# Query blocks blanked by ScalarE, the mixture's rows normalised inside the last attention chunk, and turns of the unit matrix in three waits of TensorE

**Profiler page.** The page is one execution under the profiler, slowest core; times in us unless marked ns, Lnnn a source line. Parts: engine busy times, 40 slices in busy tenths (PEclk is TensorE's granted clock), DMA queues, the critical chain, the costliest instruction groups (busy, mean ns, idle before and its releaser), DMA issues. The chain is left out here.

```text
span 734.7 us, 15591 instructions
## 1 busy us (share of the span) xinstructions
PE 640.3 (87%) x5538; PEld 535.2 (73%) x5538; DVE 465.1 (63%) x1258; ACT 354.5 (48%) x991; POOL 279.9 (38%) x276
## 2 busy tenths in 40 slices
PE   6698899999999999999679459999967699989995
PEld 6576778878787887888568336666646588878885
DVE  5669777575767758566739658787766733354431
ACT  3355456465656646565536125565532222255531
POOL 3055557343433333344410253534410177006561
PEclk9999999999999999999899779999995799999999
DMA  9220600000000000000005932433311011316321
GB/s 292 66 66 1 97 2 1 7 0 7 0 7 0 7 0 0 0 0 1 1 13 157 285 79 73 106 79 102 81 37 42 4 53 32 77 48 160 52 18 15
DMA packets 54699, 38.02 MB, mean 52 GB/s; under 512 B 4854, under 2 KB 49962, under 8 KB 54653
## 3 DMA queue, kind: packets, MB, share of 16 engines
q1 hardware_dynamic: 46924, 28.67, 14.5%
q0 software_dynamic: 7152, 7.51, 5.3%
q10 hardware_dynamic: 576, 1.25, 0.5%
HBM read 16.56 MB, written 6.38 MB: 31 GB/s over the span
## 5 line engine op out<-in xcount | busy, mean ns | idle before, releaser
L379 POOL TENSOR_TENSOR probs<-probs,rec 128x1024 f32<-128x1024 f32 x64 | 121.3, 1896 | 217.9 <-DVE rec L855 217.9
L465 ACT ACTIVATE probs<-psS,nmx 128x256 f32<-128x256 f32 x256 | 118.2, 481 | 3.3 <-DVE nmx L846 3.3
L2270 DVE TENSOR_TENSOR m_a<-m_s,m_psU 128x256 f32<-128x256 f32 (+1 forms) x96 | 42.4, 443 | 63.8 <-ACT m_s L2085 63.7
L2085 ACT ACTIVATE m_s<-m_psG 128x256 f32<-128x256 f32 (+1 forms) x96 | 38.5, 402 | 83.3 <-PE m_psU L1978 83.2
L846 DVE TENSOR_REDUCE nmx<-psS 128x4 f32<-128x1024 f32 x64 | 77.6, 1214 | 1.1 <-PE psS L616 1.1
L616 PE MATMUL psS<-k,q 64*128 64x256 f32 x512 | 72.5, 402 | 3.4 <-ACT probs L465 3.4
L627 PE MATMUL psT<-ident,probs 128*128 128x128 f32 x512 | 68.2, 277 | 0.0
L475 ACT COPY probs<-psT 128x512 f32<-128x512 f32 x64 | 37.5, 586 | 55.8 <-PE psT L627 53.1
L453 ACT ACTIVATE q<-psM,cols 128x256 f32<-128x256 f32 x64 | 26.9, 472 | 73.5 <-PE psM L552 73.4
L643 PE MATMUL psM<-probs,v 128*64 128x128 f32 x512 | 53.9, 287 | 8.3 <-DVE probs L851 4.6
L627 PEld LDWEIGHTS psT<-ident,probs 128*128 128x128 f32 x512 | 59.0, 143 | 0.8 <-issue 0.5
(11 more groups left out here) (295 smaller groups left out, 1648.4 us busy)
## 6 DMA issues: line engine op xcount, KB each, us to landing
s_kc<-k1T SPq DMA_DIRECT2D x16, 256.0 KB
s_k_blocks<-k1T SPq DMA_DIRECT2D x64, 48.0 KB
s_q_blocks<-wq POOLq DMA_DIRECT2D x64, 48.0 KB, 2.4
s_k_blocks<-zeros SPq DMA_DIRECT2D x1, 2048.0 KB, 10.0
s_q_blocks<-zeros SPq DMA_DIRECT2D x1, 2048.0 KB, 9.8
sgu_raw<-in_L_ffn_rg SPq DMA_DIRECT2D x8, 256.0 KB, 3.4
sgu_raw<-in_L_ffn_ru SPq DMA_DIRECT2D x8, 256.0 KB, 4.0
rd<-in_L_ffn_rd SPq DMA_DIRECT2D x8, 256.0 KB, 4.3
```

What stands on the lines that cost most here:

```text
L379: pool.tensor_tensor(part, part, rec[:, unit % 2, :].rearrange("p (h k) -> p h k", k=1).to_broadcast([P, 4, 256]), ALU.mult).then_inc(prob ...
L465: last = act.activation(pr[:, slot, r, i, :], psS[:, unit, r, 256 * i:256 * i + 256], ACT.Exp, bias=nmx[:, unit, h:h + 1], accum_out=total ...
L2085: act.activation(s[:, k % 2, 0:n], psG[:, k % 2, 0:n], ACT.Silu).then_inc(s_ready, 1)
L2270: dve.tensor_tensor(dst, s[:, k % 2, 0:n], psU[:, k % 2, 0:n], ALU.mult).then_inc(a_ready, 1)
```

**Timings so far.**

| what | value |
|---|---|
| time, median of 3 runs | 737.82 us (737.06 to 739.39) |
| the profiled execution's own time, and its span | 736.46 us, 734.7 us |
| busy share of the span: PE, PEld, DVE, ACT, POOL | 87%, 73%, 63%, 48%, 38% |
| mean of one multiply `m_a<-m_s,m_psU` on DVE (L2270) | 443 ns, x96 |
| mean of one Silu `m_s<-m_psG` on ACT (L2085) | 402 ns, x96 |
| mean of one copy of 128 x 512 from PSUM by ACT (L475) | 586 ns |

**Task.**

```python
x = x + xattn_0(_layernorm(x), ctx_1024)
x = x + ffn_0(_layernorm(x))                    # 0.5 * (silu(y) @ w2 + b2), plus its own residual
x = x + xattn_1(_layernorm(x), ctx_1024)        # softmax(q k / sqrt(8)) v, 16 heads of 8, then @ Wo + bo
x = x + mixture(_layernorm(x))

def mixture(x):                                 # 8 experts, top 2, capacity 1.25 * T / 8 = 320
    xf = x.reshape(T, h)
    xn = xf * rsqrt(mean(xf * xf) + eps)        # eps 1.19e-7
    topk_p, topk_i = top_k(softmax(xn @ router_w.T), 2)
    rw = topk_p / sum(topk_p)
    # per expert: the first 320 of its tokens, in order
    gate, up = silu(xg @ rg), xg @ ru
    routed = scatter_add(dispatch, (gate * up) @ rd * weight)
    shared = silu(x @ sg) * (x @ su) @ sd
    return shared + routed
```

**Patch.**

- The query blocks are zeroed by two copies on ScalarE (128 x 2048 each), ahead of `silu(2)` and of `hi_x(0)`; the DMA that did it is gone, the value blocks' fill goes ahead of the second batch's keys, and GpSimd waits for the value blocks and the query blocks by semaphores of their own. On VectorE the first maxima and their split go ahead of `prepare(2)`, and `prepare(3)` goes into the first chunk. A one-element Exp and a one-element Silu on ScalarE are put where the function that follows changes.
- `u` lies in the free end of the keys' buffer. The rows' statistics of the first 12 tiles are taken in the last chunk's first half and tiles 0 to 11 normalised in its second half and behind it; the root of the mean square comes from the same Newton steps.
- In the mixture the rows are turned in four parts, two of them, and all the logits, between the first products of the shared expert; the logits go to psD's second bank. The 16 `max` and 16 `max_index` for each choice become reductions and comparisons over all tiles at once. The count of the chosen moves from product 4 to product 8. The experts' outputs have four buffers for two.
- TensorE turns the unit matrix (`idle_turns`, results unused): 12 times ahead of `up(1)`, 5, 4 and 12 times in the attention's end, 8 times in the mixture's start and 3 times ahead of each of eight products.

The diff, cut to its core:

```diff
+def idle_turns(pe, bank, ident, count):
+
+
+    for _ in range(count):
+        pe.transpose(bank[:, 0:128], ident[:], ident[:])
...
+    def root_of_squares(self, dst):
+
+        self.chain.add(self.dve.tensor_tensor(dst, self.y[:, 1, :], self.v[:, 0, :], ALU.mult)).wait()
+        self.chain.add(self.dve.tensor_tensor(dst, dst, self.y[:, 0, :], ALU.mult)).wait()
...
+        m.u = k1T[:].bitcast(F32).rearrange("p g n -> p (g n)")[:, at:at + B * ROW].rearrange("p (t d) -> p t d", t=B)
...
-    def fill(sp, dst, src):
-        sp.dma_start(dst, src.rearrange("p (t d) -> p t d", t=1).to_broadcast([P, dst.shape[1], P])).then_inc(m.blank, 16)
+    def fill(sp, dst, src, filled):
+        sp.dma_start(dst, src.rearrange("p (t d) -> p t d", t=1).to_broadcast([P, dst.shape[1], P])).then_inc(filled, 16)
...
     def blank_blocks(sp):
-        fill(sp, m.k_blocks[:].bitcast(F32).rearrange("p b g j s -> p (b g j) s"), m.zeros[:, 0:P])
+        fill(sp, m.k_blocks[:].bitcast(F32).rearrange("p b g j s -> p (b g j) s"), m.zeros[:, 0:P], m.blank)
         sp.wait_ge(m.blank, 16)
         place_keys(sp, 0, 0, 0)
+        fill(sp, m.v_wide[:].rearrange("p a b h (x d) -> p (a b h x d)", d=32).rearrange("p (t d) -> p t d", d=P), m.ones[:], m.v_blank)
         place_keys(sp, 0, 1, 1)
-        fill(sp, m.q_blocks[:].bitcast(F32).rearrange("p b g j s -> p (b g j) s"), m.zeros[:, 0:P])
-        fill(sp, m.v_wide[:].rearrange("p a b h (x d) -> p (a b h x d)", d=32).rearrange("p (t d) -> p t d", d=P), m.ones[:])
...
-                pool.wait_ge(blank, 48)
+                pool.wait_ge(m.v_blank, 16)
                 place_values(0, 0, 0, 0)
                 place_values(0, 1, 1, 0)
                 pool.wait_ge(misc_done, 3)
-                pool.wait_ge(blank, 48)
+                pool.wait_ge(q_blank, 2)
                 place_queries(0, 0)
                 place_queries(0, 1)
...
+                idle_turns(pe, m.psZ[:, 1, :], m.ident, 12)
                 up(1)
...
                 turn_values(B - 1)
+                idle_turns(pe, psO, m.ident, 5)
                 transpose_attended(end, "at'", B, 1)
+                idle_turns(pe, psO, m.ident, 4)
                 project_out(end, "wo'")
+                idle_turns(pe, psO, m.ident, 12)
...
+                def blank_queries(b):
+                    act.copy(q_blocks[:, b].rearrange("p g j s -> p (g j) s"),
+                             m.zeros[:, 0:P].rearrange("p (t d) -> p t d", t=1).to_broadcast([P, 4 * G, P])).then_inc(q_blank, 1)
+
                 silu(0)
                 silu(1)
                 scale_h(2)
+                blank_queries(0)
                 silu(2)
                 scale_h(3)
+                blank_queries(1)
                 hi_x(0)
                 silu(3)
                 hi_q(1, 0)
                 hi_q(2, 1)
+                act.activation(m.touched[:], m.cols[:, 0:1], ACT.Exp)
...
                 copy_values(B - 1)
+                act.activation(m.touched[:], m.cols[:, 0:1], ACT.Silu)
...
+                def normalise_for_mixture(part):
+
+                    for t in range(4 * part, 4 * part + 4):
+                        last = dve.tensor_scalar(m.u[:, t, 0:D], m.x[:, t, :], m.mean_var[:, t, 0:1], m.rstd[:, t:t + 1], ALU.subtract, ALU.mult)
+                    last.then_inc(m.u_ready, 1)
...
-                prepare(2)
                 for u in range(AHEAD):
                     row_max(u, 0, u)
                 split_maxima(0, 0)
+                prepare(2)
+                lo_x(3, 4)
                 ff_residual(2)
-                lo_x(3, 4)
-                prepare(3)
...
                         if c.first and w == 0:
+                            prepare(3)
                             ff_residual(3)
                             chain.wait()
...
-                        if c.last and w == 2:
+                        if c.last and w == 0:
                             early.aggregate()
                             early.guess()
-                        if c.last and w == 3:
-                            for _ in range(3):
-                                early.step()
-
-                late, early = RowStatistics(dve, chain, m, 8, B), RowStatistics(dve, chain, m, 0, EARLY)
+                            early.step()
+                        if c.last and w == 1:
+                            early.step()
+                            early.step()
+                            early.root_of_squares(m.rms[:, 0:EARLY])
+                        if c.last and w >= 2:
+                            normalise_for_mixture(w - 2)
+
+                late, early = RowStatistics(dve, chain, m, 8, B), RowStatistics(dve, chain, m, 0, EARLY, second=RMS_EPS)
...
                 copy_attended(end.fill("at'"))
+                normalise_for_mixture(2)
                 residual(end.fill("wo'"), PAIRS - 1)
...
-        eo = sb("m_eo", [P, 2, len(SLOT_TILES), D])
+        eo = sb("m_eo", [P, 4, len(SLOT_TILES), D])
...
-        X_ROUTER, X_UT, X_LOGITS, X_PLACE, X_XGT = 0, 1, 5, 6, 7
-        ROUTER_COUNT = 4
+        X_ROUTER, X_UT, X_PLACE, X_XGT = 0, 1, 5, 6
+        ROUTER_COUNT = 8
+        scores_in = psD[:, 1, :]
...
-                for f in range(4):
+                def turn_inputs(f):
                     n = X_UT + f
                     at_least(pe, x_done, n - 1)
...
                     last.then_inc(x_full, 1)
-                pe.wait_ge(x_done, X_LOGITS)
-                for t in range(B):
-                    part = slice(t * P, (t + 1) * P)
-
-                    at = t * 2 * E
-                    pe.matmul(psX[:, X_LOGITS % 2, at:at + 2 * E], uT[:, 0, part], rwT[:, :, :].rearrange("p h e -> p (h e)"),
-                              start=True, stop=False)
-                    last = pe.matmul(psX[:, X_LOGITS % 2, at:at + E], uT[:, 1, part], rwT[:, 0, :], start=False, stop=True)
-                last.then_inc(x_full, 1)
...
+                def logits_of(f):
+                    pe.wait_ge(x_done, X_UT + f + 1)
+                    for t in range(4 * f, 4 * f + 4):
+                        part = slice(t * P, (t + 1) * P)
+
+                        at = t * 2 * E
+                        pe.matmul(scores_in[:, at:at + 2 * E], uT[:, 0, part], rwT[:, :, :].rearrange("p h e -> p (h e)"),
+                                  start=True, stop=False)
+                        last = pe.matmul(scores_in[:, at:at + E], uT[:, 1, part], rwT[:, 0, :], start=False, stop=True)
+                    last.then_inc(logits_full, 1)
+
+                turn_inputs(0)
+                turn_inputs(1)
+                idle_turns(pe, psD[:, 0, :], m.ident, 8)
+                pe.wait_ge(x_done, X_UT + 1)
+
                 def count_chosen():
 
                     pe.wait_ge(mask_ready, 1)
+                    pe.wait_ge(x_done, X_PLACE)
...
+                            if sec.first and k == 1:
+                                turn_inputs(2)
+                                logits_of(0)
+                                logits_of(1)
+                            if sec.first and k == 2:
+                                turn_inputs(3)
+                            if sec.first and k == 3:
+                                logits_of(2)
+                                logits_of(3)
                             tile = sec.tile0 + k
+                            if sec.first and 5 <= k < 13:
+                                idle_turns(pe, psD[:, 0, :], m.ident, 3)
                             at_least(pe, a_ready, tile - 1)
...
+                        if sec.first and b == 1:
+                            pe.wait_ge(logits_read, 1)
...
-                for f in range(4):
-                    hi(X_UT + f, uT[:, 0, f * 512:(f + 1) * 512])
+                hi_of_inputs = lambda f: hi(X_UT + f, uT[:, 0, f * 512:(f + 1) * 512])
+                hi_of_inputs(0)
+                hi_of_inputs(1)
...
                             k = b * sec.tiles + f
+                            if sec.first and k in (1, 2):
+                                hi_of_inputs(k + 1)
                             act.wait_ge(gu_full, sec.tile0 + k + 1)
                             act.activation(s[:, k % 2, 0:n], psG[:, k % 2, 0:n], ACT.Silu).then_inc(s_ready, 1)
...
-                            at_least(act, added, sec.i * (32 * len(SLOT_TILES)) + (b - 1) * (16 * len(SLOT_TILES)))
+                            at_least(act, added, (sec.i * 2 + b - 3) * (16 * len(SLOT_TILES)))
                             for c, (at, rows) in enumerate(SLOT_TILES):
-                                last = act.activation(eo[0:rows, b, c, :], psD[0:rows, b, c * P:(c + 1) * P], ACT.Identity,
+                                last = act.activation(eo[0:rows, 2 * (sec.i % 2) + b, c, :], psD[0:rows, b, c * P:(c + 1) * P], ACT.Identity,
...
-                late = RowStatistics(dve, chain, m, EARLY, B)
-                normalise_rows(0, EARLY)
+                late = RowStatistics(dve, chain, m, EARLY, B, second=RMS_EPS)
```

(141 more changed lines are left out.)

7 lines of the change are left out of this document (removed).

**Predicted.** Two waits of TensorE on the path to the end were taken to bound the kernel: 12 us at the second attention's start and 14 us at the mixture's start, summing to 26 us, giving 711.5 us, range 704 to 721.

**Effect.** Run time went down by 3.5%.

The kernel with the change takes 712.65 us (median of 4 runs, 711.04 to 713.43); the kernel before, beside it, 738.29 us (4 runs). The ratio is 0.965, with a 95% interval of 0.9625 to 0.9676: 25.6 us less. The profiled execution has a span of 710.2 us, 24.5 us less than the 734.7 us of before.

A forecast was written before the change was run, and what follows sets the result against it.

The forecast's parts named there:

- The start of the second attention: TensorE's 14.5 us wait for query blocks: zeros moved to ScalarE, first queries land near 414 us; a gain of 12 us.
- The mixture's start: VectorE's chain from 548.1 to 591.6 us: TensorE starts products near 551, chain ends at 577; a gain of 14 us.
- The turns: Unit matrix turns on TensorE: together with the four output buffers, worth under 1 us each way.
- weak point: Mixture's first round: if the clock stays at half, TensorE paces that round and 5 to 8 us of gain are lost.
- The four output buffers: Buffers for the experts' outputs in the mixture: together with the turns, worth under 1 us each way.
- What lies behind the first down products: Rest of the kernel: TensorE at 85 to 98% busy, moves along; the scatter has slack of some 10 us.
- The other side: Expert loads hold queries back to 424 us; half-clock turns and logits stretch the first round: 741 us; no chance given.

**Why the prediction was right, and which of its terms were not.**

The prediction was 711.5 us with a range of 704 to 721; the kernel took 712.65 us against 738.29 before. The main causes are the two that it named. The zeros of the query blocks no longer stand in SyncE's DMA queue: TensorE's first product with query blocks starts 11.5 us earlier, and 8.1 us of that reach the mixture (with the zeros alone put back into the queue the kernel took 723.28 us). At the mixture's start VectorE's chain became shorter and overlaps the first products: the stretch from the block's start to the first down products took 43.5 us before, 25.7 us after, and 31.5 us even with all turns of the unit matrix left out. That 26 us were forecast and 24.5 us lie between the profiles is in part luck: one size was 3.9 us too large, another 3.8 us too small, and of that second one 5.8 us hang on the turns, which the prediction put under 1 us.

**The start of the second attention: 12 us forecast, 8.1 us left at the mixture.** The step itself was right: TensorE's first product with query blocks was forecast near 414 us and started at 414.89 instead of 426.42, with a wait of 2.5 us instead of 14.5. The expert loads, which now come at the same time, did not hold the queries back: from the start of the placing to the first product passed 8.4 us, 8.7 before. What was mis-sized is what the gain is worth further on. The prediction saw that the third preparation (normalised rows and two sums on VectorE) moves into the first chunk, but gave it no price, and took the 12 us to the end of the sum. Ahead of the seventh product TensorE waited 5.8 us for VectorE's row maxima instead of 3.2, the products behind ran at half clock, and 3.4 us were paid back there. VectorE's new order is enough for this: with the zeros put back into the queue VectorE stood idle for 11.7 us ahead of that place, and TensorE still waited 5.9 us there. Whether the old order would lose less with the zeros gone was not tried. With only the third preparation put back ahead of the chunk the wait was 3.0 us, but the kernel took 712.38 us all the same, as a wait of 5.5 us came up earlier; the preparation took VectorE 6.1 us there instead of 2.6, while GpSimd was busy with the expert weights. The Trainium skill, "TensorE: Matmul & The Clock Gate", section "Architectural detail: the array is 16× 32×32, not 1× 128×128", says that VectorE takes its queue strictly in order. The trace agrees: with the zeros put back, VectorE did not take up the preparation in its 11.7 idle us, as it stood behind the maxima that VectorE waited for.

**The mixture's start: 14 us forecast, 17.8 us measured.** TensorE's first product of the shared expert was forecast 3 us after the block's start and came after 2.2 us (18.5 before). VectorE's first multiply came after 7.0 us (6 forecast). From there to the first down products passed 18.8 us, 23 forecast: the multiplies took 6.2 us (7 forecast; the last of the sixteen fell behind the first down products), the router's work between them 8.8 us (11 forecast), and VectorE was idle for 3.8 us (5 left for handovers). So every term of that sum was too large. The router's was too large by its own working, as some thirty instructions of 0.2 to 0.3 us and two halves of 0.7 add up to 7.4 to 10.4 us. (The base of 737.82 us less 26 is 711.8, not 711.5.) The rows normalised in the last attention chunk are worth up to 3.7 us here: normalised in the mixture again, the stretch was 3.7 us longer, part of it at half clock, and the kernel took 716.08 us. The attention's end took no longer for having them (102.9 us with, 103.0 us without, from the ninth product with query blocks to the block's start). With all turns left out the stretch is 12.0 us shorter than before, which is what the rows and the new order of turns, logits and choice give without the clock's help; the first product of the shared expert came 2.7 us after the block's start there too. That the larger part of these 12.0 us is the new order is read from the traces; the order was not undone by itself.

**The turns: "under 1 us each way" forecast, 6.0 us measured.** This step failed. The prediction gave it no working. With all turns left out the kernel took 718.69 us: the granted clock fell to 0.50 at the mixture's start and stayed there until about 562 us, and the stretch took 31.5 us instead of 25.7. The prediction had the price itself right, as its weak point: it said that a clock at half would lose 5 to 8 us of the gain. It did not see that the turns decide whether the clock stays up. In the kernel before, the clock stood at 0.50 from 550 to 570 us, the last ten of them with TensorE busy throughout: a row that spoke against the change's new order alone bringing it back. Some of the turns would have been nearly enough: left out only in the mixture the kernel took 713.84 us, only in the attention's end 712.82 us, so either of these two sets alone keeps most of the gain. Whether the turns alone, in the kernel before, would give anything was not tried. The four output buffers, in the same term, were not undone; no gain of theirs shows behind the first down products.

**What lies behind the first down products** was forecast to move along unchanged, and took 144.5 us for 143.1. The 1.4 us are in the first expert round, where the trace shows matmuls of 0.47 us instead of 0.31 from 623 to 626 us, behind a wait of 1.8 us that was there before too (1.84 us). It is not an accident of one profile: in the profile of each of the six kernels with a part put back or left out, the granted clock falls to 0.50 in the same round, and 144.5 to 145.9 us pass behind the first down products; in the one profile of the kernel before it stays at 1.00 there. Why the changed kernels lose the clock behind a wait that was there before stays open.

**The other side**, 741 us, needed the expert loads to hold the queries back to 424 us, and the first round at half clock to take longer than the chain saves. The first did not happen (414.89), and even at half clock the stretch stays 12.0 us shorter.

**What to carry to other kernels.**

A wait that is removed gives back its full length only as long as no other engine becomes the next limit: look at what the other queues did meanwhile (here VectorE, idle for 12.4 us before and then busy for 19.6 of 23 us), and price work that is moved between what others wait for, even if it is short (2.6 us of preparation made one wait 2.6 us longer). Where a DMA writes constants into a buffer, ask what stands behind it in the same queue; two copies of 1.9 us on an engine with idle time brought the first product 11.5 us forward, and 8.1 us of that reached the mixture. Ahead of a stretch in which TensorE is close to the limit, read its granted clock as a term of its own: the stretch to the first down products took 25.7 us at 1.00 and, without the turns, 31.5 us at a mean of 0.69, and unused turns in a wait that exists anyway cost nothing that these runs show.

**What the runs showed of the hardware that was not expected.**

With all turns left out, the granted clock fell to 0.50 at 542 us, where TensorE had waits around the attention's last products, and stayed at 0.50 until about 562 us, although TensorE is shown busy throughout 546 to 562 us. With only the turns of the attention's end left out it had fallen just as low, and after the eight turns in the wait for the first split rows it rose to 1.00 at about 545 us, 4 us into the block. The Trainium skill, "TensorE: Matmul & The Clock Gate", section "What's actually happening", says that the slow clock is the default and activity releases it; the second case agrees, and the first has 16 us of busy time at 0.50, so there the measurement decides: a busy engine in the profile did not mean the higher clock.

The same instructions meet the clock differently from profile to profile. In the attention's first chunk the granted clock fell to 0.71 at 414 to 416 us in the changed kernel's profile, while in the profile with the rows put back into the mixture, whose code up to there is the same, it stayed at 1.00 until 426 us; the ninth product with query blocks started 22.2 us and 20.9 us behind the first. The Trainium skill, "TensorE: Matmul & The Clock Gate", section "What's actually happening", says that a kernel's count of slow matmuls varies from run to run, and these two profiles agree. A difference of one or two us in this kernel is therefore read from a stretch and its clock, not from one profile's span.

VectorE's operations did not keep their length either. Four normalisations of 128 x 128 took 1.10 us in the changed kernel's first chunk and 3.75 us in the kernel with the preparation put back ahead of the chunk; GpSimd stood idle beside the former and was busy for 6.08 of the 6.16 us of the latter's preparation. In the kernel without any turns the second preparation's four took 3.31 us, with GpSimd busy for 3.22 of them. That the one makes the other longer fits these rows; no run isolates it.
